# Score products of three attentions on 32-row strips of the array

## The chip, the cores and the metric

The kernel runs on all eight cores of one Trainium2 chip, each core with its own two of the sixteen sequences; the cores don't exchange anything. The metric is the device time in microseconds of the slowest core. A core has TensorE (matrix products, results go to the eight banks of PSUM), VectorE, ScalarE, GpSimd and a queue for DMA (SyncE). Each engine works its own list of instructions in order and waits on semaphores.

## What is computed

Two transformer layers over x (16 sequences of 112 tokens, 256 wide) with a context of 375 tokens a sequence, all in float32. Cut to its shape:

```python
x = x + attn0(ln(x))        # one head of 64, causal
x = x + xattn0(ln(x), ctx)  # 16 heads of 16: softmax over own tokens and softmax over context, gated sum
x = x + ffn0(ln(x))         # butterfly weights, gelu
x = x + attn1(ln(x))        # 16 heads of 16, rope, causal
x = x + xattn1(ln(x), ctx)  # 16 heads of 16, rms-normed q and k, no own tokens
x = x + ffn1(ln(x))         # weights and activations rounded to FP4 in blocks of 16
# in each attention, per head h:
scores = einsum('bqhd,bkhd->bhqk', q, k) / sqrt(16)
```

The change concerns `scores` in the three attentions with 16 heads, which the code calls x, r and c.

## The kernel before

Queries and keys lie transposed, 256 features as two groups (`m`) of 128 partitions with 8 heads of 16 features each. A head alone fills 16 partitions, so the kernel multiplies on all 128 and masks: `Q[:, b, u, r, :]` holds, for each of the 16 heads of a batch, a copy of the 128 feature rows that is zero outside that head. `pmask` has eight columns, one per head of a group, and `queries(b, m)` is written by VectorE in one operation of 8 x 112 columns (`x_queries` L1228, `r_queries` L1344, `c_queries` L1373). `u` is a group of four heads, `r` the head in it; `head(u, r)` is the head's true number.

- x: `x_scores(b, g)` multiplies two heads by own and context keys (487 columns, L369) into a pair of banks, `x_maxima` (L1243) and `x_exponentials` (L892) follow, `x_turn` (L379) transposes the probabilities, `x_turned` (L1256) copies them, `x_weighted` (L395) multiplies by V; there each head's result has its own strip of 32 columns of the array.
- r: `r_scores(b, m)` takes a pair of banks for 8 heads: per bank a product that adds the causal mask (L490) and four heads (L493). `r_maxima` (L1351) takes both banks at once, then `r_exponentials`, `r_turn_scores`, `r_weighted` (L511).
- c: keys come first, `c_scores(b, j)` is two products of 125 keys by 4 heads x 112 queries (L552), `c_exponentials` one operation over both banks (L981) into one of six slots of `PT`, and `c_weighted(b, u)` (L566) follows per four heads.

`take_pair` hands out banks 0-1 and 2-3 in turn, to x_scores, r_scores, c_keys, c_scores and others; the next user waits for the last reader. `take` does so for two single banks. The order of each engine's work is written out by hand in `tensor`, `scalar`, `vector` and `gpsimd`: calls of different stages are interleaved. The butterfly weights of ffn0 are folded by GpSimd (L1633 to L1636) and VectorE (`fold_up` L1316) beside the x attention; the FP4 weights of ffn1 are rounded by VectorE (`m_scales` L1400 to L1406, `m_powers`) and GpSimd (`m_weights`) from there on.

Of the kernel before, what the change touches and what calls it, by code (L numbers as in the profile page):

```python
# [51 lines left out]
    "base": (("ident", 128), ("pmask", 2 * R), ("causal", T),  # L52
# [67 lines left out]
def build(nc, a, out):  # L120
    with ExitStack() as ctx:
# [44 lines left out]
        Q = sb("Q", [128, NB, NU, R, T])  # L166
# [61 lines left out]
        h_gate, h_prod = [[Q[0:T, b].rearrange("p u r t -> p (u r t)")[:, i * FF:(i + 1) * FF] for b in range(NB)] for i in range(2)]  # L228
# [17 lines left out]
        def queries(b, m):  # L246

            return Q[:, b, 2 * m:2 * m + 2].rearrange("p u r t -> p (u r) t")

        def head(u, r):  # L250
            return 8 * (u // 2) + 2 * r + u % 2

# [14 lines left out]
        def tensor(pe):  # L267
# [90 lines left out]
            def x_scores(b, g):  # L358

                u, half = g // 2, g % 2  # L360
                if b == 0 and g < NB:

                    pe.wait_ge(*bk.done(f"x_q{g}"))
                    pe.wait_ge(*bk.done(f"x_k{g}"))
                if g % 4 == 0:
                    pe.wait_ge(*bk.done(f"x_ck{b}{u // 2}"))
                bank = take_pair(f"x_d{b}{g}")
                for i in range(2):
                    last = pe.matmul(PS[0:T, bank + i, 0:T + TC], Q[:, b, u, 2 * half + i, :], K[:, b, u // 2, :], start=True, stop=True)  # L369
                last.then_inc(*bk.full(f"x_d{b}{g}"))  # L370
# [112 lines left out]
            def r_scores(b, m):  # L483

                if m == 0:
                    pe.wait_ge(*bk.done(f"r_q{b}"))
                    pe.wait_ge(*bk.done(f"r_k{b}"))
                bank = take_pair(f"r_d{b}{m}")
                for e in range(2):
                    pe.matmul(PS[0:T, bank + e, 0:R * T].rearrange("p (r t) -> p r t", r=R), identb[:], bcast(causalb[:], 1, R),  # L490
                              start=True, stop=False, skip_group_check=True)
                    for r in range(R):
                        last = pe.matmul(PS[0:T, bank + e, r * T:(r + 1) * T], Q[:, b, 2 * m + e, r, :], K[:, b, m, 0:T],  # L493
                                         start=False, stop=r == R - 1, skip_group_check=True)
                last.then_inc(*bk.full(f"r_d{b}{m}"))

            def r_turn_scores(b, u):
                bank = take(f"r_t{b}{u}")
                pe.wait_ge(*bk.done(f"r_d{b}{u // 2}"))
# [44 lines left out]
            def c_scores(b, j):  # L544

                bank = take_pair(f"c_s{b}{j}")
                for i in range(2):
                    u, t = (2 * j + i) // NK, (2 * j + i) % NK
                    if t == 0 and u % 2 == 0:
                        pe.wait_ge(s("c_q"), b * KD + u // 2 + 1)  # L550
                        pe.wait_ge(*bk.done(f"c_ck{b}{u // 2}"))
                    last = pe.matmul(PS[0:KT, bank + i, 0:R * T], c_K[:, b, u // 2, t * KT:(t + 1) * KT], Q[:, b, u].rearrange("p r t -> p (r t)"),  # L552
                                     start=True, stop=True)
                last.then_inc(*bk.full(f"c_s{b}{j}"))

            def c_weighted(b, u):

                if u == 0:
# [4 lines left out]
                pe.wait_ge(*bk.done(f"c_s{b}{(u * NK + NK - 1) // 2}"))  # L563
                for t in range(NK):
                    for r in range(R):
                        last = pe.matmul(PS[32 * r:32 * r + 32, SUMS[b], u * T:(u + 1) * T], V[:, b, 1 + t, head(u, r), :],  # L566
                                         PT[0:KT, ((b * NU + u) * NK + t) % 6, r * T:(r + 1) * T],
                                         start=u == 0 and t == 0, stop=u == NU - 1 and t == NK - 1, skip_group_check=True)
# [181 lines left out]
            r_turn(0)  # L750
            c_keys(0, 1)
            r_scores(0, 0)
            turn_tokens("r", 3, 1)
            c_key_squares(0, 1)
            r_project(1)
            r_scores(0, 1)
            r_turn_scores(0, 1)
            r_turn_scores(0, 0)
            c_keys(1, 0)
# [3 lines left out]
            c_key_squares(1, 0)  # L763
# [3 lines left out]
            r_scores(1, 0)  # L767
# [3 lines left out]
            r_scores(1, 1)  # L771
            output("r", 0, r_wo)
            context_values("c", c_wv, 1, 1)
            r_turn_scores(1, 0)
            r_turn_scores(1, 1)
            context_values("c", c_wv, 0, 2)
# [14 lines left out]
            c_scores(0, 0)  # L791
            c_scores(0, 1)
            turn_tokens("c", 4, 1)
            c_scores(0, 2)
            c_queries(1)
            c_weighted(0, 0)
            c_scores(0, 3)
            c_query_squares(1)
            c_scores(0, 4)
            c_weighted(0, 1)  # L800
            c_scores(0, 5)
            c_weighted(0, 2)
            c_scores(1, 0)
            turn_gate_up(0)
            c_weighted(0, 3)
            c_scores(1, 1)
            c_output(0)
            c_scores(1, 2)
            c_weighted(1, 0)
            c_scores(1, 3)  # L810
            c_weighted(1, 1)
            c_scores(1, 4)
            turn_gate_up(1)
            c_scores(1, 5)
            c_weighted(1, 2)
            turn_gate_up(2)
            c_weighted(1, 3)
# [21 lines left out]
        def scalar(act):  # L839
# [97 lines left out]
            def r_exponentials(b, m):  # L937
                name = f"r_d{b}{m}"
                act.wait_ge(s("r_max"), b * KD + m + 1)
                for e in range(2):  # L940
                    u = 2 * m + e
                    if b > 0:

                        act.wait_ge(*bk.filled(f"r_t{b - 1}{u}"))
                    for r in range(R):
# [903 lines left out]
```

## Time and profile before

| | |
|---|---|
| median of 3 runs | 246.62 us (245.62 to 247.22) |
| span of the profiled execution, slowest core | 243.9 us (all cores 241.8 to 243.9) |
| TensorE products busy | 203.6 us, 83% |
| VectorE busy | 166.1 us, 68% |
| ScalarE busy | 115.2 us, 47% |
| GpSimd busy | 102.9 us, 42% |
| share of the chain that ended last | TensorE 52%, VectorE 31%, nothing visible ("issue") 5%, DMA 5% |

The span runs from the first to the last instruction of the core; the timed runs count a little more around it. In the profile PE is TensorE's products, PEld its weight loads, DVE VectorE, ACT ScalarE, POOL GpSimd. An f32 product shows as two MATMUL records, each with its own LDWEIGHTS; a transpose as one. A time in brackets behind a row is how long its engine stood idle before it, and the arrow names what it waited for. The TensorE clock column gives the granted share of 2.4 GHz.

### The profile page before, as it was taken

How to read it: one execution, taken by the hardware profiler on the slowest of the kernel's cores; microseconds unless marked ns; L12 is line 12 of the kernel's file. 1: busy time of each engine (PE TensorE's matmuls, PEld its weight loads, DVE VectorE, ACT ScalarE, POOL GpSimd, SP SyncE). 2: the span in 40 equal slices, each digit the busy share in tenths (PEclk: the TensorE clock that was granted, in tenths of full speed). 3: DMA queues.
4: the chain of work that ended last, by engine and by line, in shares of the span. 5: the costliest groups of instructions: out<-in, count | busy, mean ns of one | idle time of the engine just before them, and what ended most of it. 6: DMA issues, size and time to landing. Idle time of an engine off the chain costs nothing.

```text
span 243.9 us, 3815 instructions; the slowest of 8 cores (241.8 to 243.9 us)
## 1 busy us (share of the span) xinstructions
PE 203.6 (83%) x1374; PEld 136.4 (56%) x1374; DVE 166.1 (68%) x317; ACT 115.2 (47%) x369; POOL 102.9 (42%) x72
## 2 busy tenths in 40 slices
PE   0989999939602999899999998979889999997665
PEld 0764765615402565567977875767545465654442
DVE  2113585899999789978668586868744417279970
ACT  3314328824350657746564744757346454642310
POOL 8200599999995003073972640005603300003720
PEclk9999999985975699999999999999999999999997
DMA  5999996000000000000000000000000000000000
GB/s 130 294 344 330 329 349 229 0 0 0 3 0 0 0 3 0 1 0 4 3 0 4 0 0 0 3 0 1 3 0 1 3 0 3 0 0 3 0 19 19
DMA packets 2258, 12.66 MB, mean 52 GB/s; under 512 B 256, under 2 KB 960, under 8 KB 1600
## 3 DMA queue, kind: packets, MB, share of 16 engines
q1 hardware_dynamic: 2096, 12.21, 15.5%
q8 instruction: 11, 0.18, 0.3%
q10 hardware_dynamic: 144, 0.21, 0.2%
q14 instruction: 7, 0.06, 0.1%
HBM read 12.19 MB, written 0.23 MB: 51 GB/s over the span
## 4 chain that ended last, share of the span: by engine, by line
PE 52%; DVE 31%; issue 5%; DMA 5%; ACT 3%; POOL 2%; SPq 1%; DVEq 0%
PE PS L552 8%; PE PS L369 8%; DVE pk_up L1316 5%; DMA pk_xaux<-xaux 5%; PE PS L302 4%; PE PS L379 4%; PE PS L493 3%; DVE m_sc L1402 2%; PE PS L395 2%; PE PS L566 2%; DVE negmax L1243 2%; PE PS L295 2%; DVE PT L1256 2%; PE PS L638 2%; DVE m_sc L1400 2%
## 5 line engine op out<-in xcount | busy, mean ns | idle before, releaser
L892 ACT ACTIVATE P<-PS,negmax 112x112 f32<-112x112 f32 x64 | 28.8, 464 | 23.4 <-DVE negmax L1243 20.7
L1646 POOL TENSOR_TENSOR pk_xown<-pk_xown 128x704 f32<-128x704 f32 x6 | 10.0, 1674 | 55.2 <-DVE pk_xown L1413 55.2
L379 PE MATMUL PS<-pk_base,P 112*125 112x112 f32 x128 | 19.2, 296 | 16.9 <-DVE PT L1256 16.8
L369 PE MATMUL PS<-K,Q 128*112 128x487 f32 x64 | 32.4, 633 | 0.2 <-DVE Q L1228 0.2
L379 PEld LDWEIGHTS PS<-pk_base,P 112*125 112x125 f32 x128 | 17.7, 205 | 23.1 <-DVE PT L1256 19.3
L1243 DVE TENSOR_REDUCE negmax<-PS 112x2 f32<-112x224 f32 (+1 forms) x32 | 19.6, 654 | 4.8 <-PE PS L369 4.8
L552 PE MATMUL PS<-Q,c_K 128*125 128x448 f32 x48 | 20.5, 553 | 0.0
L1256 DVE COPY PT<-PS 125x448 f32<-125x448 f32 x32 | 18.3, 612 | 0.9 <-PE PS L379 0.9
L1316 DVE SCALAR_TENSOR_TENSOR pk_up<-f_g,pk_up 128x257 f32<-128x257 f32 x16 | 17.1, 1125 | 0.0
L369 PEld LDWEIGHTS PS<-K,Q 128*112 128x112 f32 x64 | 11.3, 193 | 9.8 <-issue 8.9
L259 POOL TENSOR_TENSOR K<-K,V 112x352 f32<-112x352 f32 x3 | 2.7, 890 | 33.1 <-DVE V L1385 33.1
L981 ACT ACTIVATE PT<-PS 125x896 f32<-125x896 f32 x12 | 11.0, 914 | 8.7 <-PE PS L552 8.1
L892 ACT ACTIVATION_READ_ACCUMULATOR P<-PS,negmax 112x1 f32 x64 | 13.2, 206 | 0.0
L552 PEld LDWEIGHTS PS<-Q,c_K 128*125 128x125 f32 x48 | 8.3, 187 | 6.0 <-issue 5.7
L1648 POOL TENSOR_TENSOR pk_xown<-pk_xown 128x704 f32<-128x704 f32 x6 | 10.1, 1688 | 0.5
L1173 DVE TENSOR_SCALAR xn<-X,meanvar,rstd 112x256 f32<-112x256 f32 x12 | 5.9, 493 | 5.9 <-ACT rstd L845 5.9
L849 ACT ACTIVATE f_g<-PS 128x257 f32<-128x257 f32 (+1 forms) x12 | 5.5, 456 | 9.2 <-PE PS L425 5.3
L616 PE MATMUL PS<-pk_up,xnT 128*112 128x352 f32 x32 | 9.8, 459 | 0.0
L289 PE MATMUL PS<-pk_base,xn 112*128 112x112 f32 x20 | 4.1, 293 | 6.8 <-DVE xn L1173 6.2
L1644 POOL TENSOR_TENSOR pk_xown<-pk_fp,m_sc 128x704 f32<-128x704 f32 x6 | 8.4, 1392 | 3.2 <-DVE m_sc L1406 3.0
L843 ACT ACTIVATE logvar<-meanvar,eps 112x1 f32<-112x1 f32 x12 | 3.5, 293 | 13.1 <-DVE meanvar L1167 13.0
L849 ACT ACTIVATE xnT<-PS 128x224 f32<-128x224 f32 x12 | 4.3, 356 | 10.4 <-PE PS L289 7.7
(208 smaller groups left out, 498.5 us busy)
## 6 DMA issues: line engine op xcount, KB each, us to landing
pk_fp<-fp SPq DMA_DIRECT2D x1, 2112.0 KB, 33.7
pk_up<-up SPq DMA_DIRECT2D x1, 2084.0 KB, 22.0
pk_down<-down SPq DMA_DIRECT2D x1, 2072.0 KB, 26.1
pk_xown<-xown SPq DMA_DIRECT2D x1, 1282.0 KB, 14.5
pk_rope<-rope SPq DMA_DIRECT2D x1, 1024.0 KB, 28.8
pk_cross<-cross SPq DMA_DIRECT2D x1, 768.0 KB, 15.9
pk_ctx<-ctx SPq DMA_DIRECT2D x1, 750.0 KB, 8.5
pk_xaux<-xaux SPq DMA_DIRECT2D x1, 649.0 KB, 11.0
```

What stands on the lines that cost most here:

```text
L369: last = pe.matmul(PS[0:T, bank + i, 0:T + TC], Q[:, b, u, 2 * half + i, :], K[:, b, u // 2, :], start=True, stop=True)
L379: last = pe.transpose(PS[0:KT, bank, t * T:(t + 1) * T], P[:, 2 * (g % 2) + i, t * KT:(t + 1) * KT], ident[0:T, 0:T])
L552: last = pe.matmul(PS[0:KT, bank + i, 0:R * T], c_K[:, b, u // 2, t * KT:(t + 1) * KT], Q[:, b, u].rearrange("p r t -> p (r t)"), start=Tr ...
L616: last = pe.matmul(PS[0:T, bank + gu, 0:FH], xnT[:, k, tokens(b)], m_wgu[:, k, gu * FF + h * FH:gu * FF + (h + 1) * FH], start=k == 0, sto ...
L849: act.activation(dst, src, ACT.Copy).then_inc(*bk.read(name))
L892: last = act.activation(P[:, r, at:at + n], PS[0:T, bk.at(name) + i, lo:lo + n], ACT.Exp, bias=negmax[:, b, u, r, w:w + 1], accum_out=den[ ...
L981: act.activation(PT[0:KT, n % 6:n % 6 + 2, :], PS[0:KT, bk.at(name):bk.at(name) + 2, 0:R * T], ACT.Exp).then_inc(*bk.read(name))
L1243: last = v.tensor_reduce(negmax[:, b, u, 2 * half:2 * half + 2, w], PS[0:T, bank:bank + 2, lo:hi], AX.X, ALU.max, negate=True)
L1256: v.tensor_copy(tiles, PS[0:KT, bk.at(name), 0:(NK + 1) * T].rearrange("p (t q) -> p t q", q=T)).then_inc(*bk.read(name))
L1316: last = v.scalar_tensor_tensor(out=new[:, t, :], in0=old[:, t, :], scalar=f_highc[:, j, t, 0:1], in1=f_part[:, t, :], op0=ALU.mult, op1=A ...
L1646: gp.tensor_tensor(xr, xr, magic, ALU.add).then_inc(s("m_rounded"), 1)
L1648: gp.tensor_tensor(xr, xr, magic, ALU.subtract).then_inc(s("m_rounded"), 1)
```

## The change

Two neighbouring heads fill 32 partitions. Each score product now reads only the 32 rows of its head pair (`strip(r)`), and Q holds two masked copies of all 128 rows instead of eight: even heads kept, or odd heads kept. The products of two strips, heads `r = 2 * half` and `2 * half + 1`, go to two banks of a pair. In c the two masked copies lie side by side, so a product is 125 keys by 2 x 112 queries; a call `c_scores(b, p, half)` is four products, and `c_weighted(b, p)` takes all heads of two (group, key tile) combinations, three calls per batch of 16 products instead of four of 12. `PT` is used with eight slots instead of six. In r a call covers two strips of a group, so the calls, the maxima and the exponentials come in halves. The buffer of the last layer's gate and product moves out of Q to its own tensor, and `pmask` shrinks from 8 to 2 columns.

```diff
-    "base": (("ident", 128), ("pmask", 2 * R), ("causal", T),
+    "base": (("ident", 128), ("pmask", 2), ("causal", T),
...
-        Q = sb("Q", [128, NB, NU, R, T])
+        Q = sb("Q", [128, NB, KD, 2, T])
...
+        def strip(r):
+
+            return slice(32 * r, 32 * r + 32)
...
-                    last = pe.matmul(PS[0:T, bank + i, 0:T + TC], Q[:, b, u, 2 * half + i, :], K[:, b, u // 2, :], start=True, stop=True)
+                    rows = strip(2 * half + i)
+                    last = pe.matmul(PS[0:T, bank + i, 0:T + TC], Q[rows, b, u // 2, u % 2, :], K[rows, b, u // 2, :], start=True, stop=True)
...
-                bank = take_pair(f"r_d{b}{m}")
+                bank = take_pair(f"r_d{b}{m}{half}")
+                for i in range(2):
+                    pe.matmul(PS[0:T, bank + i, 0:2 * T].rearrange("p (e t) -> p e t", e=2), identb[:], bcast(causalb[:], 1, 2),
+                              start=True, stop=False, skip_group_check=True)
                 for e in range(2):
-                    pe.matmul(PS[0:T, bank + e, 0:R * T].rearrange("p (r t) -> p r t", r=R), identb[:], bcast(causalb[:], 1, R),
-                              start=True, stop=False, skip_group_check=True)
-                    for r in range(R):
-                        last = pe.matmul(PS[0:T, bank + e, r * T:(r + 1) * T], Q[:, b, 2 * m + e, r, :], K[:, b, m, 0:T],
-                                         start=False, stop=r == R - 1, skip_group_check=True)
-                last.then_inc(*bk.full(f"r_d{b}{m}"))
+                    for i in range(2):
+                        rows = strip(2 * half + i)
+                        last = pe.matmul(PS[0:T, bank + i, e * T:(e + 1) * T], Q[rows, b, m, e, :], K[rows, b, m, 0:T],
+                                         start=False, stop=e == 1, skip_group_check=True)
+                last.then_inc(*bk.full(f"r_d{b}{m}{half}"))
...
+                bank = take_pair(f"c_s{b}{p}{half}")
+                for j in range(2):
+                    m, t = (2 * p + j) // NK, (2 * p + j) % NK
+                    for i in range(2):
+                        rows = strip(2 * half + i)
+                        last = pe.matmul(PS[0:KT, bank + i, j * 2 * T:(j + 1) * 2 * T], c_K[rows, b, m, t * KT:(t + 1) * KT],
+                                         Q[rows, b, m].rearrange("p e t -> p (e t)"), start=j == 0, stop=j == 1, skip_group_check=True)
+                last.then_inc(*bk.full(f"c_s{b}{p}{half}"))
...
-                if n >= 6:
-
-                    act.wait_ge(s("c_weighted"), (n - 5) // NK + 1)
-                act.activation(PT[0:KT, n % 6:n % 6 + 2, :], PS[0:KT, bk.at(name):bk.at(name) + 2, 0:R * T], ACT.Exp).then_inc(*bk.read(name))
+                if n >= 4:
+
+                    act.wait_ge(s("c_weighted"), (n - 4) // 2 + 1)
+                act.activation(PT[0:KT, at:at + 2, :], PS[0:KT, bk.at(name):bk.at(name) + 2, 0:R * T], ACT.Exp).then_inc(*bk.read(name))
...
-                for m in range(KD):
-                    last = v.tensor_tensor(queries(b, m), bcast(PS[:, bk.at(name), m * T:(m + 1) * T], 1, 2 * R), bcast(pmask, 2, T), ALU.mult)
-                last.then_inc(*bk.read(name))
+                v.tensor_tensor(Q[:, b], bcast(PS[:, bk.at(name), 0:KD * T].rearrange("p (m t) -> p m t", m=KD), 2, 2),
+                                bcast(bcast(pmask, 2, T), 1, KD), ALU.mult).then_inc(*bk.read(name))
```

The hand-written orders change with it. On TensorE in r, `c_keys(0, 1)` and its squares move behind all scores of the first batch, and `c_keys(1, 0)` behind the scores of the second; ScalarE and VectorE follow. TensorE's rows from the turned queries and keys of the first batch on (L480 before, L490 after); L490 and L493 before, L500 and L505 after, are the mask and the heads, L519 and L528 (L532 and L541) c_keys and its squares:

```order
L480 MATMUL PS<-pk_base,d_lowA 128x112 x4
L519 MATMUL PS<-pk_ctx,pk_cross 128x375 x2
L490 MATMUL PS<-causalb,identb 112x448
L493 MATMUL PS<-K,Q 112x112 x4
L490 MATMUL PS<-causalb,identb 112x448
L493 MATMUL PS<-K,Q 112x112 x4
L289 MATMUL PS<-pk_base,xn 128x112 x2
L528 MATMUL PS<-c_scr,pk_base 128x375
L468 MATMUL PS<-pk_rope,xnT 112x512 x2
L472 MATMUL PS<-pk_rope,xnT 112x256 x2
```

```order
L490 MATMUL PS<-pk_base,d_lowA 128x112 x4
L500 MATMUL PS<-causalb,identb 112x224 x2
L505 MATMUL PS<-K,Q 112x112 x4
L500 MATMUL PS<-causalb,identb 112x224 x2
L505 MATMUL PS<-K,Q 112x112 x4
L298 MATMUL PS<-pk_base,xn 128x112 x2
L478 MATMUL PS<-pk_rope,xnT 112x512 x2
L482 MATMUL PS<-pk_rope,xnT 112x256 x2
```

The products of c_keys(0, 1) are gone from ahead of the scores and their squares from behind the transposed tokens; both now come after r_scores(0, 1, 1).

TensorE's rows from the first c_scores on, with L552 (after: L569) the scores, L566 (L587) c_weighted, L289 (L298) turn_tokens, L535 (L548) c_queries and L542 (L555) the query squares:

```order
L552 MATMUL PS<-Q,c_K 125x448 x4
L289 MATMUL PS<-pk_base,xn 128x112 x2
L552 MATMUL PS<-Q,c_K 125x448 x2
L535 MATMUL PS<-xnT,pk_cross 128x112 x4
L566 MATMUL PS<-PT,V 32x112 x12
L552 MATMUL PS<-Q,c_K 125x448 x2
L542 MATMUL PS<-f_lowA,pk_base 128x224
L552 MATMUL PS<-Q,c_K 125x448 x2
L566 MATMUL PS<-PT,V 32x112 x12
```

```order
L569 MATMUL PS<-Q,c_K 125x224 x8
L298 MATMUL PS<-pk_base,xn 128x112 x2
L569 MATMUL PS<-Q,c_K 125x224 x4
L587 MATMUL PS<-PT,V 32x112 x16
L569 MATMUL PS<-Q,c_K 125x224 x4
L548 MATMUL PS<-xnT,pk_cross 128x112 x4
L569 MATMUL PS<-Q,c_K 125x224 x4
L555 MATMUL PS<-f_lowA,pk_base 128x224
L587 MATMUL PS<-PT,V 32x112 x16
```

The first c_weighted moves ahead of the second batch's queries, and needs the first two exponentials; the second one stands directly behind the query squares.

On ScalarE in c the order of calls stays, with the new names: the query squares and norms of the second batch (L956, L971, L973) stand between the third and the fourth exponential, as before.

## Rows read from the trace of the kernel before

**Rows 1.** The page, part 1: busy time and share of the span.
```profile
PE 203.6 (83%) x1374; PEld 136.4 (56%) x1374; DVE 166.1 (68%) x317; ACT 115.2 (47%) x369; POOL 102.9 (42%) x72
```
**Rows 2.** Stretches: length, then busy PE, PEld, DVE, ACT, POOL; clock, DMA.
```profile
54.00:78.00 24.00, 11.39 (x65) 7.34 (x66) 23.90 (x19) 8.51 (x28) 22.34 (x8) 0.71 0.00 1
78.00:102.00 24.00, 22.58 (x177) 14.44 (x177) 21.98 (x46) 15.71 (x60) 2.32 (x2) 0.88 0.00 1
102.00:128.00 26.00, 25.77 (x260) 19.61 (x258) 19.80 (x40) 14.79 (x48) 17.71 (x12) 1.00 0.01 2
...
182.00:212.00 30.00, 29.89 (x277) 17.27 (x279) 11.44 (x30) 16.57 (x28) 4.73 (x3) 1.00 0.01 1
```
**Rows 3.** The chain in order of time: start, us taken, engine, line, records.
```profile
84.28 1.05 PE PS L379 x8
85.33 0.91 PE PS L395 x32
...
102.08 1.63 PE PS L369 x4
103.71 0.86 PE PS L379 x8
...
148.87 0.79 PE PS L493 x8
...
188.55 0.71 PE PS L566 x24
189.26 1.70 PE PS L552 x4
...
191.34 1.50 PE PS L552 x4
```
**Rows 4.** Weight loads of L395 and L369: ns min/median/max, first and last start.
```profile
L395 PEld LDWEIGHTS PS<-PT,V x256: 106/110/178, 64.1 to 127.6; 125*32 125x32 f32 x128
...
L369 PEld LDWEIGHTS PS<-K,Q x64: 172/177/312, 32.4 to 115.2; 128*112 128x112 f32 x64
```
**Rows 5.** Timeline of DVE, 33 to 103 us: start, us taken, operation.
```profile
33.15 2.20 DVE L1228 SCALAR_TENSOR_TENSOR Q<-PS,pk_xown,pk_base 128x896 f32<-128x896 f32 x2
...
56.63 11.22 DVE L1316 SCALAR_TENSOR_TENSOR pk_up<-f_g,pk_up 128x257 f32<-128x257 f32 x4
...
71.86 4.08 DVE L1406 TENSOR_SCALAR m_sc<-m_sc 128x44 f32<-128x44 f32 x1
...
82.97 1.24 DVE L1243 TENSOR_REDUCE negmax<-PS 112x2 f32<-112x224 f32 x2 [0.60 <-PE PS L369]
...
102.52 0.61 DVE L1280 TENSOR_TENSOR part<-PS,wideT 128x448 f32<-128x448 f32 x1
```
**Rows 6.** Timeline of POOL, 63 to 76 us.
```profile
63.56 4.01 POOL L1633 TENSOR_TENSOR pk_down<-pk_down 128x1024 f32<-128x1024 f32 x2
67.53 3.78 POOL L1634 TENSOR_TENSOR d_w<-pk_down 128x2048 f32<-128x2048 f32 x1
71.39 4.50 POOL L1636 TENSOR_TENSOR d_w<-d_w,pk_down 128x2048 f32<-128x2048 f32 x1
```
**Rows 7.** Timelines of DVE and PE in the self-attention of the second layer.
```profile
146.34 2.08 DVE L1344 TENSOR_TENSOR Q<-PS,pk_base 128x896 f32<-128x896 f32 x2
...
149.49 0.35 PE L490 MATMUL PS<-causalb,identb 112*112 112x448 bf16 x1
149.68 0.95 PE L493 MATMUL PS<-K,Q 128*112 128x112 f32 x8
...
160.54 0.87 PE L528 MATMUL PS<-c_scr,pk_base 128*128 128x375 f32 x2 [1.30 <-ACT c_scr L952]
```
**Rows 8.** Timeline of ACT at the start of the second cross attention.
```profile
184.52 0.29 ACT L843 ACTIVATE logvar<-meanvar,eps 112x1 f32<-112x1 f32 x1 [1.62 <-DVE meanvar L1167]
...
184.95 0.90 ACT L981 ACTIVATE PT<-PS 125x896 f32<-125x896 f32 x1
...
191.38 0.45 ACT L971 ACTIVATE f_lowA<-PS,eps 128x224 f32<-128x224 f32 x1 [2.43 <-PE PS L542]
```

More of the change, by code:

```diff
@@ L542, in c_query_squares, with c_scores, c_weighted @@
                 pe.matmul(PS[:, bank, 0:KD * T], headsum, c_sq[:, b, :], start=True, stop=True).then_inc(*bk.full(f"c_qs{b}"))
[L544 to L558, printed above, removed]
+            def c_scores(b, p, half):
+                if p == 0 and half == 0:
+                    pe.wait_ge(s("c_q"), b + 1)
+                    pe.wait_ge(*bk.done(f"c_ck{b}0"))
+                if p == 1 and half == 0:
+                    pe.wait_ge(*bk.done(f"c_ck{b}1"))
+                bank = take_pair(f"c_s{b}{p}{half}")
[6 more added lines that the diff above has]
+                last.then_inc(*bk.full(f"c_s{b}{p}{half}"))
+            def c_weighted(b, p):
+                if p == 0:
                     pe.wait_ge(*bk.emptied(SUMS[b], f"c_pv{b}", fill=0))
@@ L562, in c_weighted @@
                         pe.wait_ge(*bk.done(f"c_va{b}{t}"))
[L563 to L568, printed above, removed]
+                for half in range(2):
+                    pe.wait_ge(*bk.done(f"c_s{b}{p}{half}"))
+                for j in range(2):
+                    m, t = (2 * p + j) // NK, (2 * p + j) % NK
+                    for e in range(2):
+                        u = 2 * m + e
+                        for r in range(R):
+                            last = pe.matmul(PS[32 * r:32 * r + 32, SUMS[b], u * T:(u + 1) * T], V[:, b, 1 + t, head(u, r), :],
+                                             PT[0:KT, c_slot(b, p, r // 2) + r % 2, (2 * j + e) * T:(2 * j + e + 1) * T],
+                                             start=p + j + e == 0, stop=p == NK - 1 and j + e == 2, skip_group_check=True)
                 last.then_inc(s("c_weighted"), 1)
@@ L750, in tensor @@
             r_turn(0)
-            c_keys(0, 1)
[L752 to L756, printed above, removed]
+            r_scores(0, 0, 0)
+            r_scores(0, 0, 1)
+            turn_tokens("r", 3, 1)
+            r_project(1)
+            r_scores(0, 1, 0)
+            r_scores(0, 1, 1)
+            c_keys(0, 1)
             r_turn_scores(0, 1)
             r_turn_scores(0, 0)
-            c_keys(1, 0)
+            c_key_squares(0, 1)
             r_turn(1)
@@ L770, in tensor @@
             r_weighted(0, 3)
-            r_scores(1, 1)
+            r_scores(1, 1, 0)
+            r_scores(1, 1, 1)
             output("r", 0, r_wo)
+            c_keys(1, 0)
             context_values("c", c_wv, 1, 1)
@@ L1227, in x_queries @@
                 for m in range(KD):
[L1228 removed]
+                    last = v.scalar_tensor_tensor(out=queries(b, m), in0=bcast(PS[:, bk.at(name), m * T:(m + 1) * T], 1, 2),
                                                   scalar=col["x_bq"][:, m:m + 1], in1=bcast(pmask, 2, T), op0=ALU.add, op1=ALU.mult)
@@ L1267, in factors @@
                     for m in range(KD):
-                        v.wait_ge(*bk.done(f"r_d{b}{m}"))
+                        for half in range(2):
+                            v.wait_ge(*bk.done(f"r_d{b}{m}{half}"))
                     d = den[:, b, 0:1]
@@ L1547, in vector @@
             r_queries(1)
+            c_keys(0, 1)
             r_scores_turned(0, 2)
@@ L1563, in vector @@
             factors("r", 1)
+            c_keys(1, 0)
             r_scores_turned(1, 2)
```

145 lines of the change are left out of this document (77 added, 68 removed).

## Prediction

> **What bounds the kernel now.** I read the page first. TensorE is busy for 203.6 of 243.9 us, VectorE for 166.1, ScalarE for 115.2 [rows 1]. An average says nothing of a stage, so next came the table by stretches [rows 2]. From 54 to 78 us VectorE is full (23.90 of 24.00) and TensorE is not (11.39). From 78 to 102 both are nearly full (22.58 and 21.98 of 24). From 102 to 128 TensorE has 25.77 of 26, VectorE 19.80. In the cross attention of the second layer, 182 to 212 us, TensorE has 29.89 of 30, VectorE 11.44, ScalarE 16.57. So a cheaper score product pays fully in the last stretch, partly from 78 to 128, and nowhere before 78 unless VectorE gains too.
>
> The chain gives what the products occupy; an f32 matmul is two records in it. A call of c_scores (four records of L552) takes 1.50 us, so 0.375 each or 0.84 ns a column, and 1.70 where a column-strip product (L566, 0.71 us for 24 records) stands ahead. A call of x_scores (four of L369, 487 columns) takes 1.63 us, 0.41 each [rows 3].
>
> **What the strips do to one product.** Two heads' products now lie on different 32-row strips. The trace has no row-strip product, so I bound it. Lower side: full overlap, as for column strips. L395 (112 columns, 32-column strips) puts 32 records in 0.91 us, 28 ns each, where 8 records of L493, also 112 columns on the whole array, take 0.79, 99 ns each [rows 3]. That is 3.5 of four strips side by side, although both records of a matmul follow each other on one strip. Upper side: no overlap, 1.63 us as now. I take the overlap, since the row-strip form differs from L395 only in the side that is cut, so a pair of L369 costs half, 0.81 us.
> The Trainium skill, "TensorE: Matmul & The Clock Gate", Part 3: Packing small matmuls, says that matmuls on different row groups run together, and gives 3.07 times for four row tiles; no row here shows it for rows.
>
> Entering and leaving the strips costs too. L379 x8 occupies 0.86 us between products of the whole array, and 1.05 between two of L395 [rows 3]: 0.19 for a change in and out. Each L369 pair stands alone among transposes, so it costs 0.81 + 0.19 = 1.00 instead of 1.63.
> The Trainium skill, "TensorEngine Tiling (Array Packing)", Key Properties, says that a change of tiling mode drains the engine; the 0.19 agrees.
>
> Weights: the load of 32 columns took 110 ns and that of 112 columns 177 [rows 4], so 67 ns for 80 columns, about 0.84 ns a column (estimate). Eight L493 records in 0.79 us are 99 ns each, near what 112 columns need for load (94) or product (94) alone. I assume that loads don't overlap each other. Then a c_scores call (8 records, 224 columns, 125 weight columns) has a floor of 8 x 0.105 = 0.84 us from the loads and 8 x 0.188 / 2 = 0.75 from the products. I take 0.84, plus the changes of mode. The r_scores products (112 columns, 112 weights) gain nothing in TensorE.
> The Trainium skill, "TensorE: Matmul & The Clock Gate", section "LDWEIGHTS (loading the stationary operand)", says that a load's time goes by its columns and not its rows; if loads of different strips did overlap, c_scores would come to 0.75 and r_scores to about half.
>
> **First layer's cross attention (x), 33 to 128 us.** x_queries writes 224 instead of 896 columns per op. Two of L1228 take 2.20 us; a 448-column op takes 0.61, so I put 224 at 0.38 (estimate), which brings Q of the second batch 1.4 us forward [rows 5]. With the shorter pairs VectorE reaches its first L1316 about 2 us earlier. But there it meets GpSimd: four L1316 took 11.22 us, and each L1402/L1406 on 44 columns ends where a GpSimd operation ends (L1406 at 75.94, the GpSimd operation at 75.89) [rows 5, 6]. GpSimd's chain hangs on loads, not on this attention, so its ends stay put. Two us earlier, the four L1316 are done by about 65.8 (the first of the two GpSimd operations that start at 63.56 ends near 65.6), m_scales(1) wants its L1402 at about 67.8, just after the 67.5 end, and waits as before for 71.3; L1406 again ends at 75.9. So the gain at 76 us is nil. If L1402 came 0.3 us earlier it would catch 67.5, L1406 would end at 71.3, and some 3.3 us would be kept (rival below).
>
> From 78: the pair x_scores(1,0) shrinks too, but VectorE is in fold_up until 82.4, so the maxima (82.97, after 0.60 idle) start 0.5 earlier [rows 5]. The next pairs bring it to 1.25 by 90 us. Then VectorE is full to 102 and holds it there. Two pairs from 102 to 106 add 1.2, of which 0.9 remains after VectorE, and the last pair (114) 0.6: 2.7 us at 128. Feed-forward, 128 to 146, has no score products: 2.7.
>
> **Self-attention of the second layer (r), 146 to 182 us.** r_queries is one op of 448 columns, about 0.6 us (as the 448-column op above), instead of 2.08 [rows 5, 7]; TensorE starts its scores 1.4 us earlier, also since c_keys(0,1) no longer stands ahead. But a half costs two masks of 224 columns (0.19, as one of 448 now: L490 starts at 149.49 and 0.79 + 0.19 follow per bank), 0.79 and about 0.15 for the mode, 1.1 us; a pair of halves 2.2 against 1.96 now, four times: +0.9 [rows 3, 7]. Each half takes a bank pair, so r_scores(0,1,0) and (1,1,0) wait for the exponentials of the half two earlier, and c_keys(0,1), about 1.3 us of cover before, now stands behind, waiting for r_exponentials(0,1,0) (1 us idle). What it covered was the wait of L528 (1.30) [rows 7], now gone there. Walking it through: the second batch's scores start 1.2 us earlier, r_scores(1,1) ends 0.6 later (it waits for r_exponentials(1,0,1)), then c_keys(1,0) and its squares stand where they did not. turn_tokens("c", 4, 0) comes 0.9 later than the stage's own start would give. Net -0.9, so 1.8 us at 182.
>
> **Second cross attention (c), 182.4 to 212.25.** Now: twelve c_scores at 1.50 = 18.0, eight c_weighted at 0.71 = 5.7, mode changes 8 x 0.2 = 1.6, and the rest of 29.9, 4.6, is tokens, queries, squares, three gate-up lots and c_output, as TensorE hardly waits [rows 2, 3]. After: 12 x 0.84 = 10.1; six c_weighted of 32 records at 0.91 = 5.5; 4.6; some 23 changes at 0.1 = 2.3: 22.5 us. Then the waits that 7 us less work uncovers. First, turn_tokens("c", 4, 1) needs r_o1's sum, norm and xn, and exponentials start after the same deviation (184.52, exponential at 184.95) [rows 8]; TensorE has only two calls ahead of it: idle 1.3. Second, c_weighted(0,0) needs the second exponential, 0.92 each: 0.4. Third, c_exponentials(0,1,1) stands behind c_query_squares(1) and c_query_norms(1), which wait for TensorE (2.43 idle at 191.38 now, harmless) [rows 8]; c_weighted(0,1) waits for it: 1.7. Last, at the gate-up copies and the last exponential: 0.1.
>
> 3.5 in all: 26.0 against 29.9, a gain of 3.9. The tail after 212 is not touched.
>
> **Sum.** 2.7 - 0.9 + 3.9 = 5.7 us. The profiled span is 243.9, so 238.2; the median of the timed runs is 246.6, 2.7 over that span, which I keep: 240.9 us.
>
> **The rivals.** Strips start strictly in order (chance 0.15): the second record of strip a blocks b, so a lone pair costs three slots, 1.22 + 0.19 = 1.41; c_scores come to 5 slots of 0.19 = 0.94. x then keeps about 0.8 instead of 2.7, c 3.2: 246.6 - 0.8 + 0.9 - 3.2 = 243.5. Against it: at L395 the records follow in the same way, and 32 would need 1.5 us, not 0.91 [rows 3]. The Trainium skill, "TensorE: Matmul & The Clock Gate", Part 3, states that matmuls start and end strictly in program order; the 0.91 us don't bear that out for two records of one strip.
>
> A GpSimd boundary is caught (0.12): L1402 of m_scales(1) issued before 67.5, 3.3 us kept: about 237.6.
>
> No overlap of row strips (0.12), the other side: L369 pairs cost 1.63 + 0.19, c_scores 1.5 + 0.1, r as above. x loses about 1.5, r 0.9, c 1.2 less 0.3 of waits: 246.6 + 3.3 = about 250, slower. It decides from a pair of L369 above 1.5 us.
>
> Waits grow (0.11): TensorE is saved as said, but each c_weighted waits for exponentials by another 0.5, as ScalarE would be busy for 16.6 of 26 us: 3 us of c go, 243.9.
>
> The forecast has the remaining 0.50.
>
> **How the numbers follow.** 240.9 is the likeliest case's. Its own error (load overlap 0.75 against 0.84, mode changes 0.1 either way, 1 us in r and in x) is 238 to 243.5. The range of 236.5 to 245.5 takes in the first and second and most of the fourth rival, and leaves out the third and a tenth beside. A measurement tells 1%, about 2.5 us, from no change. Faster by over 1% (under 244.15): 0.80. Within 1%: 0.11. Slower: 0.09.
>
> **What would show it.** In the changed profile: L379-like transposes between two x pairs with the pair's four records in 1.0 us (1.4: in order; 1.8: no overlap). L1406 of m_scales(1) again ending near 75.9. The table by stretches from the first c_scores to the last c_weighted near 26 us with TensorE idle for 3 to 4 of it, twice over 1 us. turn_tokens of c gaining nothing or losing against x's end. I would be wrong if the clock fell to half in the idle stretches of r or c (it fell in the 54 to 78 stretch, 0.71 [rows 2], where TensorE waits for VectorE), or if r_exponentials in halves let r gain.

## The result, and the profile after

The changed kernel takes 264.76 us (median of 4 runs, 264.24 to 266.93), the kernel before 246.50 us. The ratio is 1.076, 95% interval 1.070 to 1.082: slower by 18 us, where I had forecast 5.7 us less. In some executions the cores of one die ran at a lower clock and took longer; the times and ratios of the table below go by the others (264.65 us for the changed kernel).

The profiled execution's slowest core is core 7, span 262.9 us. First its page, busy time (answers to [rows 1]) and the line of the granted clock in 40 slices of 6.6 us:

```profile
PE 217.3 (83%) x1430; PEld 147.0 (56%) x1430; DVE 160.2 (61%) x317; ACT 115.2 (44%) x369; POOL 102.7 (39%) x72
...
PEclk9999999858655977999999878959975555569979
```

The products are cheaper, and still TensorE is busy for 13.7 us more. The clock line says why: 5s in slices 30 to 34, counted from 0 (197 to 230 us), in the second cross attention. Each core's span and mean granted clock:

```profile
core 2: 255.4 us, clock 0.864
...
core 7: 262.9 us, clock 0.823
die 0 (median of its cores): 260.4 us, clock 0.839
die 1 (median of its cores): 260.7 us, clock 0.836
```

The mean was 0.951 on the slowest core of the kernel before. Both dies are alike. The same by stretches, as in [rows 2] (length, busy PE, PEld, DVE, ACT, POOL, clock, DMA); the second cross attention now lies from 190 to 232:

```profile
54.00:78.00 24.00, 10.71 (x67) 6.73 (x67) 23.90 (x20) 8.49 (x28) 21.99 (x8) 0.64 0.00 1
78.00:102.00 24.00, 22.57 (x177) 15.28 (x178) 21.80 (x46) 16.79 (x62) 2.31 (x2) 0.72 0.00 1
102.00:128.00 26.00, 25.22 (x261) 18.91 (x261) 20.73 (x41) 13.84 (x44) 17.70 (x12) 1.00 0.01 2
147.00:187.00 40.00, 35.01 (x235) 22.43 (x234) 18.92 (x41) 18.09 (x83) 6.74 (x5) 0.83 0.00 1
190.00:232.00 42.00, 38.99 (x323) 28.19 (x326) 9.99 (x29) 16.24 (x27) 4.73 (x3) 0.54 0.01 1
```

That stage takes 42 us instead of 30, at a clock of 0.54, near the lower of TensorE's two levels (1.2 of 2.4 GHz), with TensorE busy for 38.99 of them. It isn't starved; it is slow. The chain of waits shows how slow (start, us, engine, line, records), on core 7, where L379 is the cross pair, L569 the score call of c and L587 its weighted sum:

```profile
34.63 1.00 PE PS L379 x4
...
79.34 1.90 PE PS L379 x4
...
195.19 1.65 PE PS L587 x32
196.84 1.79 PE PS L569 x8
...
227.53 1.79 PE PS L569 x8
```

and on core 2, whose clock fell later:

```profile
191.80 0.97 PE PS L587 x32
192.78 0.95 PE PS L569 x8
...
202.31 1.79 PE PS L569 x8
204.10 1.65 PE PS L587 x32
```

At full clock the operations cost what I had worked out (the cross pair 1.00, forecast 1.00; a call of c 0.95, forecast 0.84 and a change of mode). At the half level they cost 1.90, 1.79 and 1.65, so a call is dearer than on 128 rows before (1.50 to 1.70 [rows 3]).

By stage, on core 7 of both kernels (before in brackets): the first score product of r starts at 146.2 (147.1), the first of c at 190.0 (180.9), the last weighted sum of c ends at 232.4 (211.0), the span at 262.9 (242.5). So up to r 0.9 us are gained, the stretch of r loses 10.1 (43.8 against 33.7), that of c 12.3 (42.4 against 30.1), the tail gains 1.0: together some 20.4, the difference of that core's spans. Core 7 lost most in r: on the other seven cores of the changed kernel r took 39.3 to 41.5 us.

### The profile page after: what moved, and what is told of

It reads as the page before. It is cut to its first block, busy times and chain, and to the rows that moved or that the text cites. A ratio compares the mean times of both kernels' runs of the same rounds, so it can differ in the third digit from the quotient of the medians.

```text
span 262.9 us, 3934 instructions; the slowest of 8 cores (255.4 to 262.9 us)
## 1 busy us (share of the span) xinstructions
PE 217.3 (83%) x1430; PEld 147.0 (56%) x1430; DVE 160.2 (61%) x317; ACT 115.2 (44%) x369; POOL 102.7 (39%) x72
## 4 chain that ended last, share of the span: by engine, by line
PE 46%; DVE 32%; issue 7%; ACT 6%; POOL 4%; DMA 2%; SPq 0%; DVEq 0%; ACTq 0%
PE PS L569 7%; DVE pk_up L1345 5%; PE PS L587 4%; PE PS L311 4%; DVE PT L1284 3%; DVE negmax L1271 3%; PE PS L304 3%; PE PS L532 3%; DVE m_sc L1430 3%; PE PS L379 2%; PE PS L608 2%; DMA pk_first<-first 2%; PE PS L389 2%; DVE m_sc L1428 2%; PE PS L359 1%
## 5 line engine op out<-in xcount | busy, mean ns | idle before, releaser
L389 PE MATMUL PS<-pk_base,P 112*125 112x112 f32 x128 | 21.7, 322 | 19.0 <-DVE PT L1284 19.0
L389 PEld LDWEIGHTS PS<-pk_base,P 112*125 112x125 f32 x128 | 18.6, 222 | 28.0 <-DVE PT L1284 23.9
L569 PE MATMUL PS<-Q,c_K 32*125 32x224 f32 x96 | 20.4, 570 | 0.0
L379 PE MATMUL PS<-K,Q 32*112 32x487 f32 x64 | 19.0, 670 | 0.7 <-ACT P L915 0.7
L1345 DVE SCALAR_TENSOR_TENSOR pk_up<-f_g,pk_up 128x257 f32<-128x257 f32 x16 | 17.0, 1124 | 0.0
L569 PEld LDWEIGHTS PS<-Q,c_K 32*125 32x125 f32 x96 | 12.8, 288 | 4.4 <-issue 2.9
L587 PE MATMUL PS<-PT,V 125*32 125x112 f32 x192 | 10.3, 394 | 1.9 <-ACT PT L1005 1.9
L1320 DVE COPY wideT<-PS 128x448 f32<-128x448 f32 x2 | 1.2, 625 | 17.2 <-PE PS L587 17.2
L587 PEld LDWEIGHTS PS<-PT,V 125*32 125x32 f32 x192 | 8.0, 168 | 5.0 <-issue 5.0
L298 PE MATMUL PS<-pk_base,xn 112*128 112x112 f32 x20 | 4.0, 297 | 8.0 <-DMA pk_first<-first 6.9
L1201 DVE TENSOR_SCALAR xn<-X,meanvar,rstd 112x256 f32<-112x256 f32 x12 | 6.9, 581 | 6.2 <-ACT rstd L868 6.2
L1680 POOL TENSOR_TENSOR pk_xown<-pk_xown 128x704 f32<-128x704 f32 x6 | 10.1, 1687 | 0.5
L532 PE MATMUL PS<-pk_ctx,pk_cross 128*128 128x375 f32 x16 | 8.6, 678 | 1.3 <-ACT pk_first L970 1.3
```

The lines of the kernel that those rows point to most:

```text
L379: last = pe.matmul(PS[0:T, bank + i, 0:T + TC], Q[rows, b, u // 2, u % 2, :], K[rows, b, u // 2, :], start=True, stop=True)
L389: last = pe.transpose(PS[0:KT, bank, t * T:(t + 1) * T], P[:, 2 * (g % 2) + i, t * KT:(t + 1) * KT], ident[0:T, 0:T])
L532: last = pe.matmul(PS[:, bank, 0:TC], c_wk[:, k, m * 128:(m + 1) * 128], ctxT[:, b, k, :], start=k == 0, stop=k == KD - 1)
L569: last = pe.matmul(PS[0:KT, bank + i, j * 2 * T:(j + 1) * 2 * T], c_K[rows, b, m, t * KT:(t + 1) * KT], Q[rows, b, m].rearrange("p e t -> ...
L1345: last = v.scalar_tensor_tensor(out=new[:, t, :], in0=old[:, t, :], scalar=f_highc[:, j, t, 0:1], in1=f_part[:, t, :], op0=ALU.mult, op1=A ...
L1680: gp.tensor_tensor(xr, xr, magic, ALU.subtract).then_inc(s("m_rounded"), 1)
```

## The experiments

Two theories of the clock. **A:** products on few rows of the array let the granted clock fall, however busy TensorE is. **B:** the idle time that the shorter products and new waits leave does it. A second question came up with the first results, whether r lost by its order (**C**) or by the clock alone (**D**).

The kernels that read 128 or 64 rows need more masked copies of the queries, so in them the gate and product tiles of the feed-forward lie in that memory again, as before the change. In the table "r" is the time from r's first score product to c's first, "c" from there to the end of c's last weighted sum, both of one core whose granted clock stands beside them; the ratio is to the kernel before, with its 95% interval. The kernel before was timed anew beside each group of runs (medians of 245.5 to 246.5 us), so between groups the ratios compare better than the times.

| kernel | rows read in x, r, c | core | r | c | clock | us | ratio (interval) |
|---|---|---|---|---|---|---|---|
| before | 128, 128, 128 | 7 | 33.7 | 30.1 | 0.951 | 246.5 | |
| after | 32, 32, 32 | 7 | 43.8 | 42.4 | 0.823 | 264.65 | 1.076 (1.070 to 1.082) |
| whole_all | 128, 128, 128 | 3 | 38.5 | 32.1 | 0.950 | 254.77 | 1.036 (1.030 to 1.043) |
| whole_c | 32, 32, 128 | 3 | 40.7 | 32.1 | 0.905 | 257.13 | 1.044 (1.039 to 1.049) |
| c_short | 32, 32, 128 (half the work) | 3 | 40.6 | 25.1 | 0.915 | 247.73 | 1.008 (1.004 to 1.012) |
| c64_serial | 32, 32, 64 alone | 7 | 40.9 | 49.8 | 0.859 | 273.46 | 1.112 (1.107 to 1.118) |
| half64 | 64 + 64 in all | 7 | 40.6 | 27.9 | 0.935 | 247.05 | 1.005 (1.002 to 1.008) |
| half64_rone | the same, r in before's order | 7 | 33.1 | 26.3 | 0.956 | 239.43 | 0.975 (0.972 to 0.978) |
| whole_rone | 128 in all, r in before's order | 3 | 33.7 | 33.8 | 0.944 | 250.38 | 1.019 (1.015 to 1.023) |
| x_strips | 32, 128, 128, r in before's order | 3 | 33.8 | 32.1 | 0.914 | 247.99 | 1.010 (1.006 to 1.014) |
| c32 | half64_rone, c on 32 + 32 | 7 | 33.1 | 42.6 | 0.852 | 256.06 | 1.041 (1.036 to 1.045) |
| x32 | half64_rone, x on 32 + 32 | 7 | 33.0 | 28.0 | 0.908 | 242.51 | 0.985 (0.981 to 0.990) |
| half64_norms | half64_rone, one wait mended | 7 | 33.0 | 25.1 | 0.948 | 237.26 | 0.963 (0.959 to 0.968) |

**whole_all**: the new order and calls, all rows. Its edit in c; x and r likewise:

```diff
-                        last = pe.matmul(PS[0:KT, bank + i, j * 2 * T:(j + 1) * 2 * T], c_K[rows, b, m, t * KT:(t + 1) * KT],
-                                         Q[rows, b, m].rearrange("p e t -> p (e t)"), start=j == 0, stop=j == 1, skip_group_check=True)
+                        last = pe.matmul(PS[0:KT, bank + i, j * 2 * T:(j + 1) * 2 * T].rearrange("p (e t) -> p e t", e=2), c_K[:, b, m, t * KT:(t + 1) * KT],
+                                         Q8[:, b, 2 * m:2 * m + 2, 2 * half + i], start=j == 0, stop=j == 1, skip_group_check=True)
```

> The order, the calls and the banks of the changed kernel, but every score product reads all 128 rows of eight masked copies again. Theory A (the granted clock fell because products on 32 rows count for less than products on 128, however busy TensorE is): the clock stays at the 0.94 to 0.96 of before, the pair of cross products takes 1.63 us again, time 244 to 250 us. Theory B (it fell because the new order and the new waits leave TensorE idle): the order is kept, so the clock falls again, below 0.88, and the time is 258 us or more.

The clock is that of before on every core (0.939 to 0.957), for A. The time is not: 254.77 us, 4.8 above my range for A. Of the 8.3 us lost against before, 4.8 are in r (38.5 against 33.7), and not to the clock, which is 1.00 from 144 to 182 us on core 0: that is the order, question C. Another 2.0 are in c (32.1 against 30.1), mostly waits: TensorE idles for 2.4 of 33 us there, for 0.1 of 30 before [rows 2]. And four of the eight cores (1, 4, 5, 7) have a stretch of 3.4 us at the half level at r's start, where r takes 39.9 to 40.2 us; before has none in r or c on any core. So on all rows, too, short falls come with the new order.

**whole_c**: only the edit of c above.

> x and r as in the changed kernel, on 32 rows; only the score products of c read all 128 rows, in the same calls and order. Theory A: the call of c costs 1.7 us at full clock against 1.79 us on 32 rows at half clock, and c's other products run at full clock: c takes some 30 us instead of 42, so 250 to 254 us, the clock near 1.0 from 190 us on, the half-clock stretches ahead of it as in the changed kernel. Theory B: the clock falls in c too, as the waits at its start are still there; 262 us or more (the call would be 3.4 us).

c takes 32.1 us (cores 2, 3 and 7) instead of 42.4. On core 7, by stretch:

```profile
193.00:226.00 33.00, 30.42 (x332) 26.70 (x330) 11.96 (x32) 16.89 (x29) 4.74 (x3) 1.00 0.01 2
```

The clock is full, though TensorE is idle for 2.6 of 33 us, about as much as in the changed kernel's c (3.0 of 42). On the other five cores one stretch of 3.4 us at the half level fell into c, which takes 33.8 us there. The time is 3 us above the range of A: these stretches are a part of it, and on its slowest core, 7, the clock stayed at the half level from 66.7 to 107.6 us, in x, and r's first score product starts at 152.1 us. That longer calls mend the clock doesn't yet rule out B, as they leave a smaller share idle; the next two kernels do.

**c_short**: all rows, but as short as two strips. It is whole_c with the second product of each pair left out.

```diff
-                    for i in range(2):
+                    for i in range(1):
...
-                act.activation(PT[0:KT, at:at + 2, :], PS[0:KT, bk.at(name):bk.at(name) + 2, 0:R * T], ACT.Exp).then_inc(*bk.read(name))
+                act.activation(PT[0:KT, at:at + 2, :], bcast(PS[0:KT, bk.at(name), 0:R * T], 1, 2), ACT.Exp).then_inc(*bk.read(name))
```

> x and r as in the changed kernel. In c every product reads all 128 rows, but only the first of the two strips of a pair is computed and the exponentials read its bank twice (so half of the scores of c are left out). A call of c is then as short as on two strips (some 0.9 us at full clock) and TensorE waits as much, but all its rows work. Theory A: the clock holds in c (0.95 or more from 190 us on), c takes 26 us as forecast, 247 to 250 us. Theory B: it falls as in the changed kernel (0.54), c takes some 42 us, 262 to 266 us.

```profile
186.00:211.00 25.00, 20.93 (x280) 16.93 (x279) 11.47 (x31) 16.11 (x27) 4.75 (x3) 1.00 0.01 2
```

TensorE is idle for 4.07 of 25 us, more than in c of the changed kernel, and the clock stays at 1.00; no core has a stretch at the half level in c. B falls for c: the idle time that the strips leave there doesn't bring it down. c took 25.1 us, where I had forecast 26.0 for the strips at full clock.

**c64_serial**: the opposite, busy TensorE with half of its rows.

```diff
-                        last = pe.matmul(PS[0:KT, bank + i, j * 2 * T:(j + 1) * 2 * T], c_K[rows, b, m, t * KT:(t + 1) * KT],
-                                         Q[rows, b, m].rearrange("p e t -> p (e t)"), start=j == 0, stop=j == 1, skip_group_check=True)
+                        last = pe.matmul(PS[0:KT, bank + i, j * 2 * T:(j + 1) * 2 * T].rearrange("p (e t) -> p e t", e=2), c_K[slice(64 * half, 64 * half + 64), b, m, t * KT:(t + 1) * KT],
+                                         Q8[slice(64 * half, 64 * half + 64), b, 2 * m:2 * m + 2, 2 * half + i], start=j == 0, stop=j == 1, skip_group_check=True)
```

> x and r as in the changed kernel (32 rows). In c each product reads 64 rows, and the two of a pair the same 64, so that they run one behind the other: the calls cost what they cost on 128 rows (1.7 us at full clock) and TensorE waits as little as in whole_c (257.3 us, clock near 1.0 in c), but only half of its rows work. Theory A (the rows at work count): the clock falls in c, to 0.5 to 0.8, calls of 3.4 us, 265 to 280 us. Theory B (only idle time counts): as whole_c, 256 to 259 us.

```profile
186.00:200.00 14.00, 11.74 (x117) 9.52 (x116) 4.53 (x10) 6.68 (x12) 4.73 (x3) 1.00 0.01 2
200.00:237.00 37.00, 36.73 (x223) 27.96 (x215) 7.56 (x22) 10.01 (x16) 0.00 (x0) 0.50 0.00 1
```

From 200 to 237 us TensorE is busy for 36.73 of 37 and gets half of its clock. c takes 49.8 us against 32.1 in whole_c, which differs from it by the rows alone: 17.7 us.

The Trainium skill, "TensorE: Matmul & The Clock Gate", Part 1: The HAM clock gate, says that the gate goes by how busy TensorE has been. These two kernels differ from that taken as time at work: 84% busy kept the full clock, 99% busy on 64 rows had half.

**half64**: two products side by side again, but on 64 rows each. The pair is the heads of strips half and half + 2, and four masked copies keep the other head pair of the 64 rows out.

```diff
-    "base": (("ident", 128), ("pmask", 2), ("causal", T),
+    "base": (("ident", 128), ("pmask", 4), ("causal", T),
...
-        def strip(r):
-            return slice(32 * r, 32 * r + 32)
+        def rows_of(i):
+            return slice(64 * i, 64 * i + 64)
...
-                        rows = strip(2 * half + i)
+                        rows = rows_of(i)
...
-                                         Q[rows, b, m].rearrange("p e t -> p (e t)"), start=j == 0, stop=j == 1, skip_group_check=True)
+                                         Q[rows, b, m, half].rearrange("p e t -> p (e t)"), start=j == 0, stop=j == 1, skip_group_check=True)
```

> All stages in the order of the changed kernel, but each score product reads 64 rows and two products side by side read all 128: a pair takes the heads of row strips half and half + 2, and four masked copies replace the two. The time of a pair is that of the changed kernel (1.00 us for the cross pair at full clock). Theory A: with twice the rows at work the clock falls less: above 0.90 over the span, 240 to 250 us. Theory B: the same waits, the same clock (0.82 to 0.86), 260 to 266 us.

Clocks of 0.908 to 0.950, 247.05 us: 17.6 us less than the changed kernel, in the same order. x now brings what I had forecast: r's first score product starts at 143.9 us on core 7, before the change at 147.1 on that core. c is 27.9, with one stretch of 3.4 us at the half level in it, and 26.4 on the three cores without one. What is left is r, 40.6.

**half64_rone** tests C. One call for each m again, its eight products in two banks (on 64 rows the two halves of a call come one behind the other on the same rows, so they may share the banks), and c_keys and c_key_squares back in their places:

```diff
-            r_scores(0, 0, 0)
-            r_scores(0, 0, 1)
+            c_keys(0, 1)
+            r_scores(0, 0)
             turn_tokens("r", 3, 1)
+            c_key_squares(0, 1)
             r_project(1)
-            r_scores(0, 1, 0)
-            r_scores(0, 1, 1)
-            c_keys(0, 1)
+            r_scores(0, 1)
```

> The kernel of 64 rows (half64), but r in the order and with the waits of before: one call for each m again, its eight products in two banks, the two side by side on 64 rows each; one maximum operation and eight exponentials behind each call. Theory C (r lost time by its order: twice the calls and maxima, and the cross keys moved behind them; in half64 its first score product stands 38 to 41 us ahead of c's first, 32.5 us in the kernel before): that stretch goes back to 32 us or less, some 6 us gained, 239 to 242 us, 0.97 to 0.985 of before. Theory D (r lost time by the granted clock alone, or by something ahead of it): no gain, 246 to 248 us.

r is back at 33.1 us (33.7 before; the 32.5 in my expectation was a misreading) and the time is 239.43: 7.6 us gained, somewhat more than the 6 of C, and inside its range. TensorE's waits from 144 to 182 us on core 0 of each (us in total, times, longest), half64 first:

```profile
PE PS L532 <- ACT pk_first L970: 1.6, 1, 1.6
PE PS L500 <- ACT pk_up L970: 1.6, 2, 1.3
PE PS L500 <- DVE Q L1373: 1.3, 1, 1.3
PE PS L541 <- ACT c_scr L976: 0.7, 1, 0.7
```

```profile
PE PS L541 <- ACT c_scr L973: 2.0, 2, 1.3
PE PS L418 <- DVE pk_attn L1381: 0.6, 1, 0.6
```

L500 is the first product of r_scores, L532 of c_keys. With c_keys behind the halves nothing stands between r's scores and the exponentials (L970) and queries (L1373) they need: 4.5 us of waits, where half64_rone pays 1.3 more at L541. A part of the gain is clock: half64 has two stretches of 3.4 us at the half level in r and one in c on core 7 (from 145.8, 166.3 and 197.0 us), half64_rone none between 82 and 227 us. The cores of half64 tell the two parts of r apart. On core 0 no stretch at the half level fell into r, and it took 37.7 us: order and calls alone cost 4.6 against 33.1. On the six cores with 6.8 us at the half level it took 40.6 to 41.0, on core 3 with 13.7 us it took 43.5: some 3 us more, and 6. The order and calls of r are all that differs between the two kernels, so these falls came with them, and a fall with idle time, as B has it, is likely there; no run tests it by itself.

**whole_rone**: the same edit of r on whole_all.

> whole_all (order, calls and banks of the changed kernel, all 128 rows), but r in the order and calls of before. What is left of the new order is c's. Theory C: the stretch from r's first score product to c's first falls from 38.6 to 32.5 us and the time from 254.8 to 247 to 249 us. Theory D: 253 us or more.

r 33.7 instead of 38.5, as long as before, and 4.4 us gained in time: C. It stays 1.4 us above my range. c is 33.8 us on this core and three others: a stretch at half clock (195.9 to 199.3 us here) fell into it, so all rows don't exclude every fall.

**x_strips** changes x alone; with the score products, VectorE writes two masked copies of x's queries there instead of eight:

```diff
-                    last = pe.matmul(PS[0:T, bank + i, 0:T + TC], Q8[:, b, u, 2 * half + i, :], K[:, b, u // 2, :], start=True, stop=True)
+                    last = pe.matmul(PS[0:T, bank + i, 0:T + TC], Q[rows, b, u // 2, u % 2, :], K[rows, b, u // 2, :], start=True, stop=True)
```

> As whole_rone, but the cross products read 32 rows of two copies: this part of the change alone. Theory A: the clock falls more in the cross stage than in whole_rone (half-clock stretches near 50 to 60, 66 to 85 and 95 to 102 us), so that most of the 2.7 us are given back: within 1.5 us of whole_rone. Theory B: the cross stage's stretches at half clock come from TensorE's waits for VectorE, which are the same in both: 2 to 3 us faster than whole_rone.

The ratio is 0.9 points below whole_rone's, 2.3 us, which looks like B. But where x ends it is not there: r's first score product starts at 148.0 us on core 3, 148.2 in whole_rone. The 1.7 us between them are in c, where whole_rone's stretch at half clock lay. In x the clock fell as A has it: the half level held from 48.4 to 58.6, 65.4 to 85.9 and 96.2 to 103.0 us on core 3, where whole_rone has it from 52.5 to 55.9 and 66.2 to 83.2. But VectorE's work on the queries differs as well, so on this pair alone A and B stay open for x; x32 below is the cleaner test.

**c32** and **x32**: half64_rone with one stage back on 32 rows, nothing else (order, calls, copies, banks and columns stay; which head lies in which bank follows the strips). The edit of c32; that of x32 does the same to x:

```diff
-                        rows = rows_of(i)
+                        rows = strip(2 * half + i)
...
-                                         Q[rows, b, m, half].rearrange("p e t -> p (e t)"), start=j == 0, stop=j == 1, skip_group_check=True)
+                                         Q[rows, b, m, i].rearrange("p e t -> p (e t)"), start=j == 0, stop=j == 1, skip_group_check=True)
```

> half64_rone (239.4 us), with one thing undone: a score product of c reads the 32 rows of its head pair instead of 64, two side by side. Calls, order, masked copies, banks, columns and exponentials are the same. Theory A (the granted clock falls with the rows at work): half clock from some 10 us behind c's first product to its end, c takes 38 to 42 us instead of 26.4, 250 to 255 us. Theory B (it falls with TensorE's idle time): no difference, 239 to 241 us.

Groups by line of TensorE in c, core 7 (busy us, mean ns of one | idle before), half64_rone, then c32:

```profile
L569 PE MATMUL PS<-Q,c_K 64*125 64x224 f32 x96 | 12.3, 375 | 0.0
L587 PE MATMUL PS<-PT,V 125*32 125x112 f32 x192 | 5.8, 262 | 2.6 <-ACT PT L1002 2.6
L608 PE MATMUL PS<-pk_base,pk_fp 128*128 128x128 f32 x22 | 3.1, 280 | 0.0
```

```profile
L573 PE MATMUL PS<-Q,c_K 32*125 32x224 f32 x96 | 20.6, 574 | 0.0
L591 PE MATMUL PS<-PT,V 125*32 125x112 f32 x192 | 10.3, 394 | 1.9 <-ACT PT L1006 1.9
L612 PE MATMUL PS<-pk_base,pk_fp 128*128 128x128 f32 x22 | 5.5, 428 | 0.0
```

This is the plainest pair. The same products, and every group slows, those untouched too (the gate-up transposes 3.1 to 5.5 us). The clock from c's start to its end:

```profile
177.00:204.00 27.00, 23.08 (x329) 17.00 (x328) 11.02 (x31) 16.26 (x28) 4.74 (x3) 1.00 0.01 2
```

```profile
179.00:222.00 43.00, 39.98 (x329) 28.45 (x328) 10.51 (x30) 16.54 (x28) 4.73 (x3) 0.54 0.01 1
```

16.6 us more in time for 32 rows in place of 64, 1 us above the range of A. With c_short and c64_serial, A is shown for c: what decides there is how much of the array works at a time, not how long TensorE idles.

> half64_rone with the cross products on 32 rows instead of 64, nothing else. Theory A: the half-clock stretches of the cross stage grow from 24 to 27 us (near 50, 66 to 84) to some 35 us with one more near 95 to 102, as in x_strips: 240.5 to 243 us. Theory B: no difference, 239 to 240 us.

242.51 against 239.43: 3.1 us, 2.5 by the ratios, inside the range of A. Before 128 us core 7 spends 37.5 us at the half level, in half64_rone 17.1. r starts at 147.9 us on core 7, at 144.0 in half64_rone (146.2 to 147.9 and 143.9 to 146.5 over all cores), so what x gains on 64 rows is given back on 32. On five of the eight cores, 7 among them, one stretch of 3.4 us at the half level fell into c as well (28.0 us instead of 26.4), though c's products are those of half64_rone, where no core has one. What brings these single stretches stays open.

**half64_norms** goes for a wait that I had forecast, ahead of c's second weighted sum:

```diff
             turned_in("c", 1)
...
-            c_query_squares(1)
-            c_query_norms(1)
             c_exponentials(0, 1, 1)
+            c_query_squares(1)
+            c_query_norms(1)
```

> half64_rone with ScalarE's query squares and norms of batch 1 in c placed behind the exponentials that c's second weighted sum waits for, and TensorE's head sums of those squares behind that weighted sum. The wait of 1.9 us ahead of the second weighted sum should end some 1 us earlier; the clock should not change. If the path through c ends it: 238.0 to 238.8 us. Rival: the queries of batch 1 are then late for the first score product of batch 1, which takes over the wait: 239 to 240 us.

```profile
PE PS L298 <- DVE xn L1194: 1.2, 1, 1.2
PE PS L587 <- ACT PT L1002: 0.7, 2, 0.4
PE PS L541 <- ACT c_scr L973: 0.7, 1, 0.7
```

The longest wait for exponentials is 0.4 us instead of 1.9, and c takes 25.1. 237.26 us, ratio 0.963: faster than the kernel before by 9 us. That is 0.7 below my range, and 2.2 less than half64_rone, of which c explains 1.3; where the rest comes from stays open. This is the version I would keep.

## Why the prediction was wrong, step by step

- **x.** The step "a cross pair costs 1.00 instead of 1.63" was right at full clock (1.00), as was the one that the gain at 76 us is nil: the four L1345 took 11.21 us and L1434 ended at 75.59 (L1406 at 75.94 [rows 5]). "2.7 at 128" holds on 64 rows (3.2 us at r's start, half64 against before on core 7), while on 32 rows x brought 0.2 (x_strips against whole_rone, core 3) to 0.9 us there (after against before, core 7). x32 prices the clock there at about 3 us.
- **r, the first step that failed.** "Net -0.9": it lost 10.1 on core 7. Compared with before, whole_all splits this into 4.8 for order and calls at the same clock, and 5.3 that came with the 32 rows (0.8 to 3.0 on the other cores). half64, whose products are as cheap as the strips', still lost 4.0 with the clock full (37.7 against 33.7, core 0), where the sum had 0.9. Of the order I had the wait of c_keys for the exponentials right (1.30 at L532), but I let the rest of the exponentials and the second batch's queries come in time; they cost 2.9 us at L500 in half64. c_keys had been work to wait under, and I priced it as if it merely changed places. The strips' own saving was a little better than I had it: eight records of r_scores take 0.65 us in the timeline where L493 took 0.95 [rows 7]. Eight loads end to end would need 0.75 by the forecast's own 94 ns each, so loads of different strips overlap in part:

```profile
146.55 0.65 PE L505 MATMUL PS<-K,Q 32*112 32x112 f32 x8
...
156.39 2.87 PE L532 MATMUL PS<-pk_ctx,pk_cross 128*128 128x375 f32 x4 [1.30 <-ACT pk_first L970]
```

- **c, the step that decided.** "10.1 + 5.5 + 4.6 + 2.3 = 22.5 us, waits 3.5, 26.0" was right in its mechanics: c_short gave 25.1, and the waits came at the three places named, 1.2 for the tokens, 2.2 in all for the exponentials on core 2. What failed is that every term was taken from rows at the full level. At the half level c cost 42.4, 12.3 over before instead of 3.9 under it.
- **The clock.** I had named its fall as what would make me wrong, but for the wrong reason (idle stretches), gave it no chance of its own, and so the range ended at 245.5. None of the four rivals was the right one: strips overlapped, and the waits of c did not grow.
- I had read the clock of each stretch [rows 2] and explained its lowest value, 0.71, by TensorE's idle time alone. That reading fitted before and said nothing of what a product on fewer rows would do; no row of before could have.

## What to carry to other kernels

Price a change of TensorE's work with the granted clock as a term, at either level. Where products are cut to a part of the array and run side by side, look whether the tiles together still use all of its rows: two on 64 rows cost here the same 0.95 us a call as two on 32 (the line is from half64_norms), and kept the clock but for single stretches of 3.4 us, a difference of 16.3 us in one stage (42.6 against 26.3):

```profile
183.20 0.95 PE PS L569 x8
```

And work that stands between a product and what it waits for is cover; before it is moved, count what then stands bare (here, with twice the calls, 4.6 us, and some 3 more by the clock).

## What the runs showed that I had not expected

- A TensorE that is busy for 36.73 of 37 us can have half of its clock (c64_serial, 64 rows), and one that is idle for 4.07 of 25 us the full clock (c_short, 128 rows).
- Score products on two 32-row strips brought the fall in c, on two times 64 rows they didn't (0.54 against 1.00 in c32 and half64_rone), at equal time for the call at full clock. Single stretches of 3.4 us fell into c on 64 rows (half64, x32) and on 128 (whole_c, whole_rone) too; on 32 rows the half level held for 24 to 40 of c's 37 to 43 us. The weighted sums, on 32-column strips but 125 rows, stood in both.
- The fall came with a delay: on core 2 of the changed kernel c ran at full clock from 186.9 to 199.7 us before it fell, on core 7 only from 190.0 to 193.8. c took 37.0 us on the one and 42.4 on the other, the larger part of the 7.5 us between their spans (255.4 and 262.9).
- The clock slows every product of the stage, not those on strips alone (L612 of c32, 428 ns against 280).
